# SyncE fetches the source rows of 52 steps of a graph layer by single-row DMAs

**Profile.** One profiled execution on the slowest core, in us unless ns is written; L12 is line 12 of the kernel. 1 busy time (PEld: TensorE's weight loads), 2 busy tenths in 40 slices (PEclk: granted clock), 3 DMA queues, 4 the chain that ended last, 5 costly groups with the idle time before them and its releaser, 6 DMA issues. The chain is left out here.

```text
span 3979.9 us, 56861 instructions
## 1 busy us (share of the span) xinstructions
PE 3321.6 (83%) x15331; PEld 1708.6 (43%) x15331; DVE 2975.4 (75%) x6666; ACT 1380.6 (35%) x3970; POOL 2974.2 (75%) x3153
## 2 busy tenths in 40 slices
PE   4356764799999999994668999999999999999936
PEld 3244542344444444442423444444444444444424
DVE  6578876678888888785557888787888878787834
ACT  5335553333333333332553333333333333333310
POOL 7777777777777777776767777777777777777766
PEclk8666665899999999997579999999999999999965
DMA  7464433333333333333533334434343433444347
GB/s 204 129 185 137 128 118 120 119 113 110 120 113 113 117 112 120 111 109 115 148 105 115 121 120 128 123 124 124 115 133 115 129 119 119 128 120 121 119 132 196
DMA packets 277559, 502.18 MB, mean 126 GB/s; under 512 B 61716, under 2 KB 193556, under 8 KB 252404
## 3 DMA queue, kind: packets, MB, share of 16 engines
q1 hardware_dynamic: 170324, 290.79, 21.3%
q0 software_dynamic: 100512, 206.10, 20.4%
q10 hardware_dynamic: 6400, 1.65, 0.2%
HBM read 260.30 MB, written 237.99 MB: 125 GB/s over the span
## 5 line engine op out<-in xcount | busy, mean ns | idle before, releaser
L585 POOL DMA_INDIRECT G<-h_tab,SRC x1450 | 1368.3, 944 | 453.8 <-issue 342.3
L585 POOL DMA_INDIRECT G<-feat_tab,SRC x1403 | 1331.0, 949 | 427.7 <-issue 333.1
L712 ACT ACTIVATE pM<-G,EW 128x128 f32<-128x128 f32 x1440 | 524.3, 371 | 1409.1 <-DMA G<-h_tab,SRC 494.7
L958 DVE TENSOR_SCALAR CP<-pH,kcode 128x1024 bf16<-128x1024 bf16 x1225 | 912.8, 745 | 4.6 <-PE pM L1153 0.4
L712 ACT ACTIVATE pT<-G,EW 128x128 f32<-128x128 f32 x1413 | 508.3, 370 | 813.6 <-DMA G<-feat_tab,SRC 345.4
L958 DVE TENSOR_SCALAR U<-pR,kcode 128x1024 bf16<-128x1024 bf16 x735 | 547.7, 745 | 1.7
L1151 PE MATMUL pC<-CP,A 128*128 128x512 bf16 x1274 | 486.9, 382 | 23.8 <-DVE CP L958 23.7
L1152 PE MATMUL pC<-CP,A 128*128 128x512 bf16 x1274 | 486.7, 382 | 0.0
L897 DVE SCALAR_TENSOR_TENSOR S<-S,M,pM 128x128 f32<-128x128 f32 x780 | 270.9, 347 | 268.3 <-ACT pM L712 195.5
L1151 PE MATMUL pM<-CP,A 128*128 128x512 bf16 x1176 | 449.2, 382 | 24.9 <-DVE CP L958 24.3
L1125 PE MATMUL pH<-CP 128*128 128x98 bf16 x1563 | 298.8, 359 | 193.4 <-DVE CP L913 192.6
(11 more groups left out here) (186 smaller groups left out, 3991.0 us busy)
## 6 DMA issues: line engine op xcount, KB each, us to landing
scan<-S SPq DMA_DIRECT2D x97, 1032.0 KB
scan<-S SPq DMA_DIRECT2D x97, 1024.0 KB
GA<-h_tab ACTq DMA_DIRECT2D x1664, 0.5 KB
GA<-feat_tab ACTq DMA_DIRECT2D x1536, 0.5 KB
G<-h_tab,SRC POOLq DMA_INDIRECT x1450
G<-feat_tab,SRC POOLq DMA_INDIRECT x1403
U<-own_tab SPq DMA_DIRECT2D x48, 256.0 KB, 4.1
CP<-codes SPq DMA_DIRECT2D x25, 256.0 KB, 5.6
```

Source lines behind the costliest of these rows:

```text
L585: pool.indirect_dma_start(out=dst, out_offset=None, in_=table, in_offset=bass.IndirectOffsetOnAxis(ap=idx, axis=0)).then_inc(s, 16)
L712: act.activation(scaled(t), v, ACT.Copy, scale=EW[:, t:t + 1]).then_inc(s_mul, 1)
L958: dve.tensor_scalar(HOT[phase][:, k % NHOT, :], sources(phase).bitcast(BF16), kcode[:, j:j + 1], None, ALU.is_equal).then_inc(s_o2, 1)
```

**Old kernel.**

| | before |
|---|---|
| median of 3 runs | 3989.3 us (3980.23 to 3989.89) |
| span of the profiled execution | 3979.9 us |
| TensorE busy | 3321.6 us (83%) |
| VectorE busy | 2975.4 us (75%) |
| GpSimd busy | 2974.2 us (75%) |
| ScalarE busy | 1380.6 us (35%) |
| DMA, mean over the span | 126 GB/s |

**Task.**

```python
h0 = relu(layernorm(x))
w = edge_weight / maximum(segment_sum(edge_weight, dst), EPS)[dst]
feat = relu(h0 @ W_pool + b_pool)
neigh = segment_max(feat[src] * w[:, None], dst)            # phase 0
h = relu(normalise(h0 @ W1_self + neigh @ W1_neigh + b1))
neigh2 = segment_sum(h[src] * w[:, None], dst) / maximum(deg, 1)   # phase 1
out = x + relu(h @ W2_self + neigh2 @ W2_neigh + b2)
```

**Change tried.** SyncE gets 26 steps in each phase. In each block of sixteen steps, before it waits for the block's last combine and stores it, it issues up to 36 DMAs of one 512-byte row each, from addresses that it loads 16 at a time into registers, into one of two buffers `GP`. These 52 steps are no longer in GpSimd's list, and ScalarE's multiply reads them from `GP`. Before it refills a buffer, SyncE waits for the multiply that read it.

```diff
+SB = 36
+NGP = 2
+def sync_step(phase, m):
+    b = (P * (m + 1) + SB - 1) // SB + 1
+    return [t for t in range(T * b + 8, T * b + 12) if (phase, t) not in AAT and (phase or t not in XAT)][0]
+ROWS_SP = [(phase, sync_step(phase, m)) for phase in range(2) for m in range(26)]
+NRP = 26
+PAIR = {pt: m for m, pt in enumerate(ROWS_SP)}
...
-GORD = [(0, t) for t in SEQ if (0, t) not in PAT and (0, t) not in AAT] + \
-    [(1, t) for t in range(TS) if (1, t) not in PAT and (1, t) not in AAT]
+FETCHED = set(ROWA) | set(ROWS_SP)
+GORD = [(0, t) for t in SEQ if (0, t) not in PAT and (0, t) not in FETCHED] + \
+    [(1, t) for t in range(TS) if (1, t) not in PAT and (1, t) not in FETCHED]
...
+        GP = sb("GP", [P, NGP, D])
...
                 all_done(sp, (s_fst, s_hst)[phase], NGR)
+                if phase == 0:
+                    sp.wait_ge(s_ix, 1)
                 for b in range(NB):
...
+                    fetch_rows(phase, b)
                     sp.wait_ge(s_cmb, phase * TS + r[-1] + 1)
...
+            def fetch_rows(phase, b):
+                for q in range(SB * b, min(SB * (b + 1), P * NRP)):
+                    k, p = phase * NRP + q // P, q % P
+                    if p == 0 and k >= NGP:
+                        ph, before = ROWS_SP[k - NGP]
+                        sp.wait_ge(s_mul, ph * TS + before + 1)
+                    if p % RL == 0:
+                        ahead[:] = [sp.alloc_register(f"prow{k}_{p + r}") for r in range(RL)]
+                        sp.load(ahead, IX[len(ROWA) + k:len(ROWA) + k + 1, p:p + RL])
+                    at = sp.snap(ahead[p % RL], donate=True)
+                    sp.dma_start(GP[p:p + 1, k % NGP, :].bitcast(U8),
+                                 flat[phase][bass.ds(at, 4 * D)].rearrange("(a d) -> a d", a=1))\
+                        .then_inc(s_prow[k % NGP], 16)
...
+                elif (phase, t) in PAIR:
+                    k = PAIR[phase, t]
+                    act.wait_ge(s_prow[k % NGP], 16 * P * (k // NGP + 1))
+                    v = GP[:, k % NGP, :]
```

More of the change, by code:

```diff
@@ L90 @@
 AAT = {pt: m for m, pt in enumerate(ROWA)}
+SB = 36
[6 more added lines that the diff above has]
+PAIR = {pt: m for m, pt in enumerate(ROWS_SP)}
 ORDER = [{t: n for n, t in enumerate(steps)} for steps in STEPS]
-assert all(t < TS and pt not in PAT for pt in ROWA for t in pt[1:])
-GORD = [(0, t) for t in SEQ if (0, t) not in PAT and (0, t) not in AAT] + \
-    [(1, t) for t in range(TS) if (1, t) not in PAT and (1, t) not in AAT]
+assert all(t < TS and pt not in PAT for pt in ROWA + ROWS_SP for t in pt[1:])
+FETCHED = set(ROWA) | set(ROWS_SP)
+GORD = [(0, t) for t in SEQ if (0, t) not in PAT and (0, t) not in FETCHED] + \
+    [(1, t) for t in range(TS) if (1, t) not in PAT and (1, t) not in FETCHED]
 SLOT = {pt: n for n, pt in enumerate(GORD)}
@@ L321, in build @@
         s_arow = [sem(f"s_arow{i}") for i in range(NGS)]
+        s_prow = [sem(f"s_prow{i}") for i in range(NGP)]
         s_ixl = sem("s_ixl")
@@ L504, in store_blocks @@
                         .then_inc(s_sst[b % NS], 16)
+            ahead = []
+            def fetch_rows(phase, b):
[11 more added lines that the diff above has]
+                        .then_inc(s_prow[k % NGP], 16)
             def load_nodes(g):
@@ L1285 @@
     srcq = np.stack([srcs[:, list(quad_steps(u))].T.reshape(-1) for u in range(QN)])
-    srcr = filled(np.stack([srcs[:, t] for _, t in ROWA]), 0, P, 0)
+    srcr = filled(np.stack([srcs[:, t] for _, t in ROWA + ROWS_SP]), 0, P, 0)
     given = [filled(x, 0, NP, 0), srcs[:, order], srcq, srcr, dstx, filled(edge_weight, 0, EP, 0),
```

**Predicted.** The prediction took GpSimd's gather list to bound both phases: 3989.3 us, less 65 us for 26 gathers fewer in each, plus 5 us for TensorE and added DMA traffic, gave 3929 us, range 3912 to 3962 us.

**Outcome.** The edit saved 0.74% of the run time.

The changed kernel takes 3959.64 us (median of 4, 3952.75 to 3961.18) where the kernel before takes 3988.98 us (3980.23 to 3989.89): a ratio of 0.9926, 95% interval 0.9912 to 0.994, or 29.3 us less. Forecast were 60 us less.

The account below looks back on a forecast made before the run.

Parts of the forecast that it names:

- 52 gathers fewer: GpSimd, both phases: 26 gathers off each list, at 1.254 and 1.257 us each, take 65 us off.
- the 5 us set aside for them: TensorE, the next limit, and the added DMA traffic were expected to take back about 5 us of the gain.
- 36 rows at 0.3 us and the store make some 11 us: SyncE, each block: rows and store issue take some 11 us, so it waits again before the block ends.
- The yardstick: Block length for SyncE's work: 1758.7/97.7 = 18.0 us in phase 0, 18.7 us in phase 1.
- The way to the other side: SyncE's queue: 1 MB stores make rows cost 0.55 us, blocks 20.1 us, adding about 340 us; slower had chance 0.08.

**Why the prediction was half right.**

**What held.** The forecast began with GpSimd: it bounds both phases, never waits longer than its 0.3 us between gathers, and so 52 gathers fewer are worth 65 us. In phase 1 that is what happened: 26 gathers less and 32.1 us less with phase 1's rows alone. And with the 6656 row DMAs in place, but their addresses constant, so that SyncE loads no registers, the kernel took 3916.8 us against 3981.1, 64.4 us less. Neither TensorE, 97 and 98% busy in the middle of phase 1, nor the traffic took anything; the 5 us set aside for them were not needed.

**What failed.** The step "36 rows at 0.3 us and the store make some 11 us, so SyncE should be back at its wait before the block ends". A block cost SyncE 16.9 us in the short blocks. The price of the row itself was nearly right: its DMA (0.228 us), its register move and the gaps make 0.32 us, 11.6 us for 36. Two terms were missing. Every 16 rows there is a register load of 1.27 us, with its gap 1.35, and so 3.0 us a block. And the two rows or the load right behind the 1 MB store take 1.35 or 2.0 us longer than others, 1.5 us a block. With the store's 0.4 us these make 16.5 of the 16.9 us, 0.44 us a row over the run of 36. I had priced a row by ScalarE's DMA issues and left the loads out; they stand in the diff, and the trace before has their price, since ScalarE loads its row addresses in the same way (line 690, ns):

```profile
L690 ACTq TENSOR_LOAD <-IX x200: 1186/1236/4287, 112.5 to 3721.1; - x100
```

The Trainium skill, "DMA: Bandwidth & Descriptors", section "Latency and other measured facts", gives a register load a floor of about 600 ns. The traces lie above it: no load of 16 registers in the changed kernel took less than 1136 ns.

**The yardstick was an average.** The block was taken as 18.0 us, the phase divided by its 98 blocks. From step 128 to 563 a fifth of the steps needs no gather, and a block lasted 15.6 us before; a block of the change with its share of the 26 gathers gone, 0.28 a block, would last 15.3. There SyncE, at 16.9 us, is the slowest engine of the kernel. In phase 1 and in the rest of phase 0 a block lasts 18.7 and 18.6 us on average, and nothing was lost there.

**What SyncE already did was left out.** In blocks 1 to 11 it issues up to three loads and three stores of 256 KB beside each block's store, 6 to 7 us of its time. Together with 36 rows that is 19 to 24 us a block. Its store of block 7, where the short blocks begin, was 21 us late, and the store of block 10 went out at 370.0 us instead of 335.7.

**The main cause of the measured outcome.** SyncE needs more time than a block of phase 0 lasts, first with the table transfers and then in the short blocks: it is 34 us behind at block 10, when the transfers are all but done, and falls further behind in the short blocks that follow. Its rows and its block stores arrive after ScalarE (44 us of waits for rows) and VectorE (54 us for stores) want them, the multiplies stop, no gather buffer comes free, and GpSimd issues 260 gathers between 400 and 760 us instead of 289. 29 x 1.25 = 36 us are lost, all that phase 0 had to gain; three waits behind late rows make up 30.7 us of it. It took both halves: with the rows of phase 0 begun at block 12, behind the table transfers, SyncE was just as busy in the short blocks and nothing was lost (61.0 us less for 49 gathers); with the early rows left in and 28 instead of 36 rows in blocks 12 to 35, nothing was lost either (61.2 us less for 50). With 28 rows throughout phase 0 the kernel took 3924.1 us against 3981.1.

**The way to the other side** that the forecast named was of this kind, a row that costs more than 0.3 us, here 0.44. Its mechanism, the queue shared with the 1 MB stores, can be seen only as the 1.3 to 2 us lost right behind each store, about a quarter of what the block cost beyond 11 us. The rows with constant addresses use that queue as much and have the same slow rows behind the store; they take 12.24 us for 36 and lose nothing. And it was priced over all 92 blocks of both phases, as if each were too short; those that were too short are blocks 1 to 11, with the table transfers, and the 24 behind them. (Its own terms give some 330 us more, not 340.)

The theory I formed after the first trace was also one step short: I took the short blocks to be enough by themselves and the buffers to hide 23 us. They hid some 30 us with the rows begun at block 12, and some 34 with 28 rows in the short blocks.

**What to carry to other kernels.**

When work is put on an idle engine, compare its time per block with the shortest blocks, not with the mean, and add what the engine already does in those blocks; an engine with 393 of 410 us of waits can still become the slowest. Count every instruction of the new loop, address loads included, read them from the trace of an engine that runs the same loop already, and look at what a small DMA costs right behind a large one. When a gain is missing, find the stretch first: 29 gathers missing in one window of 360 us named the place, and variants that start the work later, or do less of it in that stretch, tested it. Lateness is also a sum: it costs nothing until the buffers are used up, here after some 35 us.

**What the runs showed of the hardware.**

- A SyncE load of 16 registers from SBUF took 1157/1268/3659 ns (min/median/max) in phase 0.
- Right behind the issue of a 1 MB store SyncE's next work was slow: the third and fourth 512-byte row took 1073 and 737 ns instead of 228, or, where a load came first, it took 3262 ns instead of some 1315. With constant addresses the rows behind the store took up to 1118 ns. In the trace before, on the other engine, all 29 of ScalarE's 200 register loads that took over 2 us ended within 4.6 us of the start of a store or table transfer on SyncE, and 17 of the 171 shorter ones did. The cause isn't shown.
- A DMA of one 512-byte row took SyncE 228 ns to issue with the address in a register, 0.32 us from one to the next with its move. With a constant address the median was 253 ns, and 36 rows took 12.24 us; what came off was two loads and the moves, 3.8 us of 16.0.
- 6656 such DMAs more, with SyncE's queue at 21.8 instead of 21.3% of the DMA engines' time, left the gathers at 944 and 949 ns and phase 1's pace unchanged. The Trainium skill, "DMA: Bandwidth & Descriptors", section "Issuing engines are not separate DMA queues", says that DMAs from all engines interleave on the same 16 DMA engines; with these 40% busy there was room.
- TensorE at 98% busy (787.45 of 800 us) with GpSimd still the limit: nearness to 100% by itself held nothing up here.
